# Five more chunks of the shared products ahead of the expert loop, four banks for the first layer of batch 0, and one silu product one merge earlier

## The diff under test

It raises `EARLY` from 10 to 11 and the chunks ahead of the expert loop from 43 to 48 (three more behind the logits of batch 1, two more in the stages of batch 3). It deals the PSUM banks anew: the first layer of batch 0 has four banks, the third shared unit has one of its own (bank 3), the units in the loop take bank 2 and the fourth down-product bank takes bank 1. In batch 0 VectorE does the relu of every second chunk of the first layer. TensorE runs four products of zeros at the start. The bias b0 and the second node block are loaded before W1, and each raw weight has its own semaphore. Several steps of ScalarE and VectorE between 90 and 150 us change places, and behind the loop the third silu product stands one merge earlier.

```diff
 LAST = 2
-EARLY = 10
+EARLY = 11
 LATE = 14
...
             w0 = at("w0", [P, H * O])
+            blank = at("blank", [P, 2 * P])
             w1 = at("w1", [P, H, KC, O])
...
         x_in = [sem(f"x_in{b}") for b in range(B)]
-        w0_in, b0_in, small_in, w1_in, b1_in, raw_in = (sem(s) for s in ("w0_in", "b0_in", "small_in", "w1_in", "b1_in", "raw_in"))
+        w0_in, b0_in, small_in, w1_in, b1_in = (sem(s) for s in ("w0_in", "b0_in", "small_in", "w1_in", "b1_in"))
+        gate_in, up_in, down_in, blank_ready = (sem(s) for s in ("gate_in", "up_in", "down_in", "blank_ready"))
         consts, vch, pch = sem("consts"), sem("vch"), sem("pch")
...
         bank = k.psum
-        L1, L2, XT = bank[1:3], bank[3:5], bank[5:7]
+        L1, L2, XT = (bank[1], bank[2], bank[7], bank[0]), bank[3:5], bank[5:7]
         LGS, RPOS, RFIN, LIST = (slice(0, 256), slice(256, 512)), slice(256, 320), slice(320, 384), slice(384, 448)
...
         CS = (bank[0], bank[7])
-        UP = (*bank[1:3], bank[6], bank[0], bank[7], bank[3], bank[4])
-        GT, GU, DN = bank[5], (bank[0], bank[7]), (bank[4], bank[3], bank[6], bank[2])
+        UP = (*bank[1:4], bank[6], bank[0], bank[7], bank[4])
+        GT, GU, DN = bank[5], (bank[0], bank[7]), (bank[4], bank[3], bank[6], bank[1])
+        def l1_bank(m):
+            return L1[m if m < KC else m % 2]
...
             if u < total_units - LATE:
-                return 0 if u >= EARLY else seq[u][1] % 2
+                return 1 if u > EARLY else u if u < 3 else (u + 1) % 2
             return (u - total_units + LATE) % len(UP)
...
             load_nodes(0)
+            sp.dma_start(b0t[:], a["b0"].rearrange("h o -> (h o)").rearrange("(p c) -> p c", c=KC)).then_inc(b0_in, 16)
+            load_nodes(1)
             sp.dma_start(w1[:].rearrange("p h c o -> p h (c o)"),
                          a["W1"].rearrange("h (p c) o -> p h (c o)", c=KC)).then_inc(w1_in, 16)
-            load_nodes(1)
             load_x(0)
...
             load_x(1)
-            sp.dma_start(gate_raw[:], a["gate_w"]).then_inc(raw_in, 16)
-            sp.dma_start(raw[:, 0:SC, :], a["sh_gate"].rearrange("(s p) d -> p s d", p=P)).then_inc(raw_in, 16)
-            sp.dma_start(raw[:, SC:2 * SC, :], a["sh_up"].rearrange("(s p) d -> p s d", p=P)).then_inc(raw_in, 16)
+            sp.dma_start(gate_raw[:], a["gate_w"]).then_inc(gate_in, 16)
+            sp.dma_start(raw[:, 0:SC, :], a["sh_gate"].rearrange("(s p) d -> p s d", p=P)).then_inc(up_in, 16)
+            sp.dma_start(raw[:, SC:2 * SC, :], a["sh_up"].rearrange("(s p) d -> p s d", p=P)).then_inc(up_in, 16)
             load_nodes(3)
             load_x(2)
-            sp.dma_start(raw_down[:], a["sh_down"].rearrange("(c p) s -> p c s", p=P)).then_inc(raw_in, 16)
+            sp.dma_start(raw_down[:], a["sh_down"].rearrange("(c p) s -> p c s", p=P)).then_inc(down_in, 16)
             load_x(3)
...
                 if j == 0:
-                    pe.wait_ge(raw_in, 64)
+                    pe.wait_ge(gate_in, 16)
+                elif j == KC:
+                    pe.wait_ge(up_in, 32)
+                elif j == 3 * KC:
+                    pe.wait_ge(down_in, 16)
                 to = begin_turn(("wt", j))
...
                     pe.wait_ge(turn_sb, turn[("nodes", b)] + 1)
-                if m >= 2:
+                if m >= KC:
                     pe.wait_ge(l1_exp, m - 1)
-                nc.tensor.matmul(L1[c % 2][:], w0[:].rearrange("f (p c) -> f c p", c=KC)[:, c, :], ctxT[:, b % 2, :],
+                if m == 5:
+                    pe.wait_ge(h1_ready, m - 1)
+                nc.tensor.matmul(l1_bank(b * KC + c)[:], w0[:].rearrange("f (p c) -> f c p", c=KC)[:, c, :], ctxT[:, b % 2, :],
                                  start=True, stop=True).then_inc(l1_done, 1)
...
                 pe.wait_ge(resthot_ready, 1)
-                pe.wait_ge(s2_ready, NT)
+                pe.wait_ge(sg_ready, 2)
                 for g in range(EG):
...
                 before = bank_before(u)
-                if u >= total_units - LATE and (before is None or bank_of(u) == 1):
+                if u >= total_units - LATE and (before is None or bank_of(u) in (0, 2)):
...
                     pe.wait_ge(y_ready, E)
-                if before is None:
+                if u == 2:
+                    pe.wait_ge(s2_ready, NT)
+                elif before is None:
                     pe.wait_ge(l1_exp, NT)
...
+            def keep_busy(n):
+                for _ in range(n):
+                    nc.tensor.matmul(bank[7][:, 0:2 * P], blank[:, 0:P], blank[:], start=True, stop=True)
+            pe.wait_ge(blank_ready, 1)
+            keep_busy(3)
             pe.wait_ge(consts, 1)
             nodes_turn(0)
+            keep_busy(1)
             pe.wait_ge(w0_in, 16)
...
             turn_logits(1)
-            fill(3)
+            fill(6)
             xn_turn(8)
...
             xn_turn(13)
-            fill(1)
+            fill(2)
             xn_turn(14)
...
             invert(1)
-            fill(1)
+            fill(2)
             invert_rest()
-            fill(4)
+            fill(3)
             place(3)
-            fill(4)
+            fill(5)
             invert(2)
...
                 elif e == 3:
-                    pe.wait_ge(shid_ready, (EARLY - 2 * SC) // 2 + SC)
+                    pe.wait_ge(shid_ready, 2 * SC)
                 nc.tensor.matmul(DN[e % 4][:], hidT[:, q % 3, 2 * v, :], dn_w[:, q % UP2, 2 * v, :], start=True, stop=False)
...
                     act.wait_ge(l2_done, (b - 1) * TB)
-                nc.scalar.activation(ex1[:, c % 2, :], L1[c % 2][:], ACT.Exp, bias=b0t[:, c:c + 1])
-                nc.scalar.activation(h1T[:, b % 2, c, :], L1[c % 2][:], ACT.Relu,
-                                     bias=b0t[:, c:c + 1]).then_inc(l1_exp, 1)
+                last = nc.scalar.activation(ex1[:, c % 2, :], l1_bank(b * KC + c)[:], ACT.Exp, bias=b0t[:, c:c + 1])
+                if b or c % 2 == 0:
+                    last = nc.scalar.activation(h1T[:, b % 2, c, :], l1_bank(b * KC + c)[:], ACT.Relu, bias=b0t[:, c:c + 1])
+                last.then_inc(l1_exp, 1)
...
                           a["W0"].rearrange("h f o -> f h o")).then_inc(w0_in, 16)
-            act.dma_start(b0t[:], a["b0"].rearrange("h o -> (h o)").rearrange("(p c) -> p c", c=KC)).then_inc(b0_in, 16)
             act.dma_start(b1bc[:], a["b1"].rearrange("h o -> (h o)").rearrange("(u d) -> u d", u=1)
...
             copy_xn(7)
+            gate_exp(0)
             copy_logits(1)
             store_rows(1)
-            gate_exp(0)
             silu(0, 0)
...
                 copy_xn(2 * TB + t)
+            silu(0, 1)
+            copy_logits(2)
+            store_rows(2)
             gate_exp(1)
-            copy_logits(2)
-            silu(0, 1)
-            store_rows(2)
             for t in range(TB):
...
             silu(0, 2)
-            gate_exp(2)
             copy_logits(3)
             store_rows(3)
+            gate_exp(2)
+            silu(1, 0)
             gate_exp(3)
...
             act.wait_ge(squared, NT)
-            silu(1, 0)
             silu(1, 1)
+            silu(1, 2)
...
                 dve.wait_ge(l1_exp, m + 1)
+                if b == 0 and c % 2:
+                    link(nc.vector.tensor_scalar(h1T[:, b % 2, c, :], l1_bank(b * KC + c)[:], b0t[:, c:c + 1], 0.0, ALU.add, ALU.max))
                 nc.vector.scalar_tensor_tensor(h1T[:, b % 2, c, :], ex1[:, c % 2, :], -1.0,
...
+            nc.vector.memset(blank[:], 0.0).then_inc(blank_ready, 1)
+            dve.wait_ge(b0_in, 16)
             for c in range(KC):
...
             scale_of(3)
+            shared_up(0, 1)
             split_low(0)
             choose(2)
-            shared_up(0, 1)
             split_high(1)
...
             split_rest()
+            shared_up(0, 2)
             choose(3)
             split_high(2)
-            shared_up(0, 2)
             split_low(2)
...
             cross_of(cross2, RTB, cross2_ready)
+            shared_up(1, 0)
             split_high(3)
...
             nc.vector.tensor_copy(spare[:], POS[:, RFIN])
-            shared_up(1, 0)
             dve.wait_ge(tbl_done, B)
...
             merge(0, 1)
+            shared_up(last, 2)
             merge(0, 2)
-            shared_up(last, 2)
             merge(0, last)
```

## The program it belongs to

```python
x = x + gat2(ctx, layernorm(x))       # two graph-attention layers, 8 heads x 64; layernorm(x) is the adjacency
xf = layernorm(x).reshape(2048, 512)
scores = softmax(xf @ gate_w.T)       # 64 experts, the best 6 of each token, each expert keeps its first 128 tokens
routed = sum over experts of w * (silu(g) * u) @ down_proj[e],  g, u = split(xe @ gate_up_proj[e])   # 512 -> 2 x 192 -> 512
shared = (silu(xf @ sh_gate.T) * (xf @ sh_up.T)) @ sh_down.T     # 512 -> 384 -> 512
x = x + routed + shared
```

## Where the time went without the edit

| what | value |
|---|---|
| time, median of 3 runs | 539.35 us |
| profiled execution, its span | 538.66 us, 537.3 us |
| busy: TensorE, VectorE, ScalarE, GpSimd | 521.9, 257.4, 167.5, 226.9 us |
| TensorE's granted clock in the 40 slices | 0.9 or more of full speed in each |
| TensorE busy in 0-20, 20-40, 40-60, 60-80, 80-100 us | 15.25, 19.30, 20.00, 19.18, 19.94 us |
| TensorE busy in 100-120, 120-140, 140-160 us | 17.09, 19.16, 19.44 us |
| VectorE busy in 80-100, 100-120, 120-140 us | 19.57, 19.52, 19.48 us |
| TensorE busy in 160-480 us | all of it |
| TensorE's wait for the raw down weights | 0.7 us, once |

### One profiled run, no edit

One profiled execution on the slowest core, in us unless ns is written; L12 is line 12 of the kernel. 1 busy time (PEld: TensorE's weight loads), 2 busy tenths in 40 slices (PEclk: granted clock), 3 DMA queues, 4 the chain that ended last, 5 costly groups with the idle time before them and its releaser, 6 DMA issues.

```text
span 537.3 us, 8210 instructions
## 1 busy us (share of the span) xinstructions
PE 521.9 (97%) x3015; PEld 355.5 (66%) x3015; DVE 257.4 (48%) x681; ACT 167.5 (31%) x344; POOL 226.9 (42%) x221
## 2 busy tenths in 40 slices
PE   6999999889999999999999999999999999999997
PEld 3445544445466878778778787877877877885433
DVE  1887679999922323323233133233233332334583
ACT  4776597776211122121111221221211211210000
POOL 4062153764152154454355453553553653544100
PEclk9999999999999999999999999999999999999999
DMA  9957286869546599999999999999999999987994
GB/s 295 381 187 264 78 274 227 321 196 400 208 135 238 173 299 345 345 329 344 346 281 343 335 313 350 305 330 345 300 345 342 342 338 342 327 166 99 360 414 190
DMA packets 54000, 155.19 MB, mean 289 GB/s; under 512 B 7296, under 2 KB 8832, under 8 KB 52416
## 3 DMA queue, kind: packets, MB, share of 16 engines
q1 hardware_dynamic: 34192, 109.47, 54.6%
q0 software_dynamic: 16320, 40.39, 31.1%
q10 hardware_dynamic: 3440, 4.72, 2.5%
HBM read 116.28 MB, written 38.28 MB: 288 GB/s over the span
## 4 chain that ended last, share of the span: by engine, by line
PE 66%; DVE 13%; DMA 13%; issue 4%; SPq 2%; ACT 2%; POOL 0%; DVEq 0%; POOLq 0%; ACTq 0%
PE bank L887 28%; PE bank L901 9%; DMA out<-y,table 8%; PE bank L756 6%; PE bank L774 6%; PE bank L876 5%; PE bank L908 5%; PE bank L657 4%; DMA raw_down<-in_sh_down 3%; DVE x L1177 2%; DMA gu_w<-out 2%; DVE bn L1180 2%; DVE ones_hi L1242 2%; PE bank L645 1%; SPq L343 1%
## 5 line engine op out<-in xcount | busy, mean ns | idle before, releaser
L887 PE MATMUL bank<-gxT,gu_w 128*128 128x128 f32 x1536 | 182.1, 276 | 0.0
L887 PEld LDWEIGHTS bank<-gxT,gu_w 128*128 128x128 f32 x1536 | 176.6, 192 | 0.3 <-issue 0.3
L1401 DVE TENSOR_TENSOR hidT<-bank,eg 64x128 f32<-64x128 f32 x192 | 55.8, 290 | 185.5 <-ACT eg L1118 183.8
L580 POOL DMA_INDIRECT out<-y,table x33 | 52.1, 1580 | 115.8 <-DVE y L1410 75.7
L756 PE MATMUL bank<-xnT,upT 128*128 128x512 f32 x192 | 88.0, 598 | 1.2 <-ACT sg L1019 0.7
L1108 ACT ACTIVATE gxT<-bank 128x512 f32<-128x512 f32 x64 | 38.2, 597 | 127.0 <-PE bank L876 127.0
L586 POOL DMA_INDIRECT gx<-rows_dram,table x64 | 63.0, 984 | 27.3 <-issue 15.2
L580 POOL DMA_INDIRECT odd_sum<-y,table x31 | 49.0, 1581 | 46.5 <-DMA odd_sum<-y,table 42.2
L1118 ACT ACTIVATE eg<-bank 128x256 f32<-128x256 f32 x64 | 24.5, 383 | 135.6 <-PE bank L887 135.6
L901 PE MATMUL bank<-dn_w,hidT 128*128 128x512 f32 x128 | 65.6, 594 | 0.5 <-DVE hidT L1401 0.5
L756 PEld LDWEIGHTS bank<-xnT,upT 128*128 128x128 f32 x192 | 34.4, 191 | 36.9 <-issue 34.1
(11 more groups left out here) (174 smaller groups left out, 435.1 us busy)
## 6 DMA issues: line engine op xcount, KB each, us to landing
gu_w<-in_gate_up SPq DMA_DIRECT2D x64, 768.0 KB, 10.3
dn_w<-in_down SPq DMA_DIRECT2D x32, 768.0 KB, 11.3
x<-in_x SPq DMA_DIRECT2D x4, 1024.0 KB, 13.8
feat_dram<-feat SPq DMA_DIRECT2D x16, 256.0 KB, 3.6
out<-shid SPq DMA_DIRECT2D x8, 512.0 KB, 4.0
odd_sum<-shid SPq DMA_DIRECT2D x8, 512.0 KB, 4.6
rows_dram<-rows ACTq DMA_DIRECT2D x4, 1024.0 KB, 9.6
gu_w<-out SPq DMA_DIRECT2D x4, 1024.0 KB, 9.7
```

The lines of the kernel that those rows point to most:

```text
L580: pool.indirect_dma_start(sums[lane(e)], bass.IndirectOffsetOnAxis(ap=table[:, e:e + 1], axis=0), y[:, e % YB, :], None, compute_op=ALU.ad ...
L887: last = nc.tensor.matmul(GU[e % 2][:, m * P:(m + 1) * P], gu_w[:, e % U, c, m * P:(m + 1) * P], gxT[:, e % 2, c, :], start=(c == 0), stop ...
L1401: last = nc.vector.tensor_tensor(hidT[h[1], q % 3, h[0], :], GU[v][u[1], u[0] * P:(u[0] + 1) * P], eg[g[1], g[0] * P:(g[0] + 1) * P], ALU. ...
```

## Forecast, written ahead of the run

TensorE was taken to bound the kernel, never stopping from 160 to 480 us and nearly full from 20 to 100. Terms: -4.3 - 2.6 + 0.8 + 0.7 + 0.8 - 0.35 = -4.95 us, giving 534.4 us, range 531.5 to 537.8.

## Timing with the edit

The kernel now needs 0.84% less time.

The kernel after takes 534.72 us (median of three runs, 534.52 to 535.12) against 539.35 us before: 4.63 us less, ratio 0.9916 with a 95% interval of 0.9893 to 0.9938. The forecast was 534.4 us in a range of 531.5 to 537.8. The profiled execution took 535.12 us with a span of 533.6 us.

The account below looks back on a forecast made before the run.

Parts of the forecast that it names:

- five chunks of the shared products: Expert loop: TensorE never stops there, so five chunks fewer, at 0.86 us each, make it 4.3 us shorter.
- its first term: Start: four banks and VectorE taking two of ScalarE's eight operations bring the last first-layer result about 1.9 us sooner.
- the wait for the raw weights: Start: the 0.7 us wait for the raw down weights goes.
- the step by which the start's gain carries through to the end: From 20 to 100 us: TensorE is nearly full, so the start's 2.6 us carry through.
- two chunks sticking out: Ahead of the loop: two chunks fall where VectorE runs without a break; 0.8 us charged for what sticks out.
- a product that now stands ahead of the last one-hot stage: Ahead of the loop: the product of batch 1 now stands before the last one-hot stage, charged 0.7 us.
- the first late unit: Behind the loop: it takes a bank the last expert used and waits 0.8 us for the last scaling.
- the silu product one merge sooner: End: the third silu product takes about 0.35 us from the 1.12 us wait before the last four products.
- The way to a slower kernel: Front: VectorE and later loads set its length, start gives nothing, chunks lengthen it 4.3 us: 540.7 us; chance of slower 0.06.

## Review

### Why the prediction was right in its sum, and where its steps were off

**The main cause: five chunks of the shared products left the expert loop for holes ahead of it.** The loop, from the first expert's gate and up products to the statistics behind the last expert, took 333.56 us before and 329.27 us after, 4.29 us less; five chunks of 0.86 us are 4.3. The front paid about 1.2 us of that. With chunks and products both put back, and all else of the change kept, the kernel took 537.77 us against 534.72: the middle is worth 3.05 us of the 4.63. The prediction had this term as 4.3 us, and it held, since TensorE runs without a break from 160 to 480 us before and after.

**The start: the gain carried through, its first term was mis-sized.** Forecast were 1.9 us from four banks and VectorE's relus and 0.7 us from the wait for the raw weights. The step that was mis-sized is the first: the last first-layer operation began 1.21 us sooner (13.83 to 12.62 us), not 1.9. ScalarE's part of the first layer ended 1.99 us sooner (13.80 to 11.81 us), but the last relu, 0.75 us long, is now VectorE's and stands behind it, a term that the sum left out.

What TensorE gained follows another step. Its next first-layer products, behind the first tile of layer two, came 1.30 us sooner (15.92 to 14.62 us). Layer two began as soon as the weights W1, which are now loaded later, had landed, at 11.08 us after a wait of 0.62 us, and its eight products then ran without a pause. In three other runs with the same start the last first-layer operation began at 12.08, 12.19 and 12.91 us, while W1 let TensorE go at 11.15, 11.03 and 10.96 us; the next first-layer products came at 14.69, 14.57 and 14.62 us. They lie within 0.12 us where the first layer's ends lie 0.83 us apart, so they fit the landing of W1 and not the end of the first layer; a run that loads W1 sooner with all else kept is not there. The end of the wait for the raw weights gave the remaining 0.78 us.

The prediction has no term for the four products of zeros at the start. In the kernel before, the first seven first-layer products began 0.81 to 1.01 us apart; in the kernel after, from the second on, 0.43 us, at a granted clock of 1.00 in both. What the zeros, the banks and the relus each give stays open, since no run took them apart. With the whole start of before put back, the first weight transpose was 1.75 us later, the experts' end 1.63 us, and the time 2.39 us longer (five runs that spread over 1.66 us), so the step by which the start's gain carries through to the end is shown.

**The cost in the front: sum nearly right, one cause wrong.** The prediction charged 0.8 us for two chunks sticking out where VectorE runs without a break, and 0.7 us for a product that now stands ahead of the last one-hot stage. Measured were 1.24 us up to the table. The product cost 0.59 us. But the chunks did not stick out: between 80 and 147 us the trace has no wait of VectorE at all. In their place GpSimd cost VectorE 0.48 us in batch 2 and 0.22 in batch 1: a product and some small sums of GpSimd now fall on VectorE's one-hot operations (16 short comparisons per batch). In batch 3 an overlap with GpSimd's issue of a DMA went away, and the 16 operations took 0.11 us less. With one pair of ScalarE's steps exchanged, so that GpSimd's product came 1.54 us sooner, the 16 operations of batch 2 took 2.25 us instead of 2.73 and the table came 0.52 us sooner; the kernel took 534.25 us, 0.47 less, which is within the scatter of its runs. The 0.22 us of batch 1 are read from the trace alone: two operations of 330 and 326 ns beside GpSimd's sums.

The Trainium skill, "SBUF — State Buffer", section "SBUF: two separate sides", says that GpSimd shares a port pair with VectorE operations that run in a two-port mode or have two inputs in SBUF (the latter against a GpSimd operation that reads SBUF); whichever starts first holds the pair for its whole instruction, and the other stands still. The trace agrees in both directions: one VectorE operation, of a group in which the middle one takes 217 ns, took 695 while GpSimd's 0.67 us product ran, which had started 0.05 us ahead of it. In the kernel before, a GpSimd product of the same shape took 2.96 us at 129.81 us, beside VectorE's half-precision operations, and ended 0.61 us behind the moment at which VectorE turned to PSUM (132.16 us); it stood through nine more VectorE operations, and not through one alone.

**The moved steps were taken one by one, and they are not independent.** The prediction priced chunks and product as separate terms. With the chunks alone put back the kernel took 548.75 us, since VectorE waited 7.6 us for products whose chunks came later; with the products alone put back it took 550.35 us, since TensorE waited 10.7 us for banks that those products free. Each is 14 to 16 us worse than the whole change, three times what it gains. The sum came out because the change moves both; it must not be read as a list of separate gains.

**The end.** Forecast were a loss of 0.8 us, since the first shared unit behind the loop (the first late unit) takes the last expert's bank, and a gain of 0.35 us from the silu product one merge sooner. The late unit waited 0.95 us for the last scaling, and 1.02 us were lost up to its start; with the ring of banks turned by one place the wait was gone, and the kernel took 534.0 us, 0.72 less, within the scatter of its runs. The wait before the last four products fell from 1.12 to 0.79 us, and the shift grew from 4.00 us at the first late unit to 4.37 there: about 0.35 us, as forecast. At the last four products the sum of the trace is -4.37 us, of the medians -4.63, of the forecast -4.95. The span is only 3.7 us shorter, as the profiled execution lost some 0.7 us behind its last products: the span ended 2.99 us after VectorE's last addition, against 2.33 before. The forecast had no such term. So its nearness to the median, within 0.3 us, is in part luck: a start forecast too large by 0.5 us and a late wait too small by 0.2 us stand against a front charged 0.3 us too much.

**The way to a slower kernel**, by which VectorE and the later loads set the front's length and the chunks lengthen it, did not come about: putting the start back moved the table by 1.67 us, and VectorE waited for no chunk. (The prediction's price for this way, 540.7 us, does not come out of its own terms: 539.35 + 0.7 + 0.8 is 540.85 us, or 540.5 with the 0.35 us of the silu product.)

### To carry to other kernels

Work that only fills holes is worth its full duration when it leaves a stage in which its engine never stops; its price is read from the chain of the stage that it enters. Before counting a filler as free, follow its buffers: its place, and the place of the step that frees its bank on another engine, must be moved together, or both engines wait for each other in turn. When a stage is made to end sooner, look at the load that the next stage needs: here W1 landed after TensorE was free. After a move, look at which operations of VectorE and GpSimd now run at the same moment, and look for single operations far above the middle duration of their group.

### What the runs showed of the hardware

- A GpSimd product of 0.67 us held up one VectorE operation, which took 695 ns where the middle one of its group takes 217, when it fell on half-precision operations in SBUF, and none when it fell on operations that read PSUM: 0.42 us each with GpSimd's product and without.
- TensorE's idle time in the two broken orders was followed by a lower granted clock: 0.85 in 140 to 160 us with the chunks alone put back, 0.79 in the same stretch with the products alone put back, against 1.00 after the change. With the chunks alone put back TensorE stood idle for 2.40 us up to 140.05 us at a granted clock of 1.00; in the next two stretches of 2 us the clock was 0.59 and 0.56, so that most of them ran at the lower level, 1.2 GHz, and from 144 us it was 1.00 again.
- VectorE's first addition behind the branch on the flag came 2.95 us after its last merge in the kernel after, 4.63 us with the exponentials of batch 3 moved and 5.04 us with the ring of banks of the late units turned, with no releaser shown. In these three profiles the span ended 2.99, 3.72 and 2.94 us after the last addition; in the five others, which show no such gap, 2.27 to 2.33 us. Why the gap comes was not tried.
